# GpSimd adds the two key chunks of the exponentials, and the denominators' products read the sum

## The edit

The six buffers of exponentials become one tile, so that two neighbouring heads can be read in one instruction. A new buffer holds the sums of four heads. After the clips of each odd head GpSimd adds chunk 0 and chunk 1 of that head and the one before, once the denominators of the group before have been formed. The denominators' products read the sums: 4 in place of 8 for each group. The scratch for GpSimd's DMA descriptors is set to 8192 bytes.

```diff
-        ex = [sb(work, f"exp{i}", [P, KT, S]) for i in range(NEX)]
+        exs = sb(work, "exp", [P, NEX, KT, S])
+        ex = [exs[:, i] for i in range(NEX)]
+        es = sb(work, "exp_sum", [P, 4, S])
...
-                    for k in range(KT):
-                        for q in range(4):
-                            last = mm(den[32 * q:32 * q + 32, :], sel[:, j % 2, :], ex[(H * c + 4 * j + q) % NEX][:, k, :],
-                                      start=(j % 2 == 0 and k == 0), stop=(j % 2 == 1 and k == KT - 1))
+                    need(pe, "exp_summed", NP * c + 2 * j + 2)
+                    for q in range(4):
+                        last = mm(den[32 * q:32 * q + 32, :], sel[:, j % 2, :], es[:, q, :], start=(j % 2 == 0), stop=(j % 2 == 1))
                     last.then_inc(sem("den_full"), 1)
...
                         last.then_inc(sem("clip_done"), 1)
+                    if cross and h % 2 == 1:
+                        need(pool, "clip_done", H * c + h + 1)
+                        need(pool, "den_full", 4 * c + h // 4)
+                        i = H * c + h - 1
+                        nc.gpsimd.tensor_tensor(es[:, i % 4:i % 4 + 2, :], exs[:, i % NEX:i % NEX + 2, 0, :],
+                                                exs[:, i % NEX:i % NEX + 2, 1, :], ALU.add).then_inc(sem("exp_summed"), 1)
...
-    nc = _bacc.Bacc("TRN2", target_bir_lowering=False, num_devices=1)
+    nc = _bacc.Bacc("TRN2", target_bir_lowering=False, num_devices=1, dynamic_dma_scratch_size=8192)
```

## The program it belongs to

```python
q, k, v = (heads(q), heads(k), heads(v))
sim = jnp.einsum('bhid,bhjd->bhij', q, k) * SCALE
sim = jnp.where(mask[:, None, None, :], sim, max_neg)
sim = jnp.clip(sim, -5.0, 5.0)
attn = jax.nn.softmax(sim, axis=-1)
out = jnp.einsum('bhij,bhjd->bhid', attn, v)
```

## Baseline

| | before |
|---|---|
| median of 3 runs | 1623.71 us |
| lowest to highest | 1614.09 to 1628.48 us |
| the profiled execution's own time | 1613.51 us |
| its span | 1611.6 us |
| TensorE matmul busy | 1432.7 us (89%) |
| VectorE busy | 1102.0 us (68%) |
| ScalarE busy | 735.5 us (46%) |
| GpSimd busy | 708.1 us (44%) |
| chain that ended last | TensorE 54%, VectorE 15%, DMA 9%, GpSimd 6% |

### One profiled run, no edit

The page is one execution under the profiler, slowest core; times in us unless marked ns, Lnnn a source line. Parts: engine busy times, 40 slices in busy tenths (PEclk is TensorE's granted clock), DMA queues, the critical chain, the costliest instruction groups (busy, mean ns, idle before and its releaser), DMA issues.

```text
span 1611.6 us, 25722 instructions
## 1 busy us (share of the span) xinstructions
PE 1432.7 (89%) x9840; PEld 1014.8 (63%) x9840; DVE 1102.0 (68%) x1658; ACT 735.5 (46%) x1477; POOL 708.1 (44%) x978
## 2 busy tenths in 40 slices
PE   6987678999999999999999999999998978667998
PEld 3633456767675867676676768575867656355775
DVE  1202988787878787878888788777787851026567
ACT  2224345454545454545545454535464522314555
POOL 4300244554545564556455455645555553400024
PEclk9998789999999999999999999999999989879999
DMA  7334021312131322212121313232212212125314
GB/s 262 96 119 153 26 75 40 69 47 69 50 69 52 81 65 56 79 54 73 47 69 46 69 50 76 59 70 41 78 45 68 62 44 34 40 83 163 107 48 138
DMA packets 95625, 119.79 MB, mean 74 GB/s; under 512 B 13072, under 2 KB 79248, under 8 KB 95376
## 3 DMA queue, kind: packets, MB, share of 16 engines
q1 hardware_dynamic: 80624, 76.02, 18.0%
q0 software_dynamic: 12288, 33.57, 7.4%
q10 hardware_dynamic: 2592, 8.56, 1.6%
HBM read 103.42 MB, written 14.68 MB: 73 GB/s over the span
## 4 chain that ended last, share of the span: by engine, by line
PE 54%; DVE 15%; DMA 9%; POOL 6%; issue 6%; ACT 4%; another core or an unknown queue 4%; SPq 2%; DVEq 0%; POOLq 0%; ACTq 0%
PE proj_bank L366 24%; PE score_bank L366 18%; PE sim_bank L366 9%; DVE cand_val L951 4%; DVE cand_idx L952 4%; DMA kT<-den_scratch 3%; DVE x_sum L976 3%; POOL v_rows L1147 3%; POOL qT_heads L1193 2%; PE score_bank L645 2%; DMA den_scratch<-pos_onehot 2%; POOL exp L1176 2%; SPq L321 1%; DMA v_rows<-in_V,top_idx 1%
## 5 line engine op out<-in xcount | busy, mean ns | idle before, releaser
L1147 POOL DMA_INDIRECT v_rows<-in_V,top_idx x256 | 245.8, 960 | 308.8 <-DVE top_idx L966 228.7
L732 ACT COPY score_row<-score_bank 128x512 f32<-128x512 f32 x512 | 298.3, 591 | 174.4 <-PE score_bank L366 113.2
L951 DVE MAX8 cand_val<-score_row 128x8 f32<-128x2048 f32 x128 | 292.0, 2281 | 114.6 <-ACT score_row L732 73.4
L1176 POOL TENSOR_SCALAR exp<-exp,exp_bound 128x256 f32<-128x256 f32 x512 | 248.6, 504 | 215.7 <-ACT exp L769 215.6
L952 DVE FIND_INDEX8 cand_idx<-cand_val,score_row 128x8 uint32<-128x2048 f32 x128 | 292.5, 2285 | 0.0
L366 PE MATMUL score_bank<-keysT_hi,qT_hi 128*128 128x512 f32 x512 | 226.4, 442 | 26.0 <-ACT score_row L732 23.4
L366 PE MATMUL score_bank<-keysT_lo,qT_hi 128*128 128x512 f32 x512 | 207.2, 405 | 0.0
L366 PE MATMUL score_bank<-keysT_hi,qT_lo 128*128 128x512 f32 x512 | 206.5, 403 | 0.0
L769 ACT ACTIVATE exp<-sim_bank 128x512 f32<-128x512 f32 x256 | 139.1, 596 | 132.3 <-PE sim_bank L366 122.5
L366 PE MATMUL sim_bank<-qT_heads,kT 64*128 64x256 f32 x1024 | 151.3, 415 | 43.9 <-ACT exp L769 19.6
L976 DVE SCALAR_TENSOR_TENSOR x_sum<-v_rows,top_weight,x_sum 128x256 f32<-128x256 f32 x256 | 146.2, 571 | 32.9 <-DMA v_rows<-in_V,top_idx 23.9
(11 more groups left out here) (168 smaller groups left out, 2351.5 us busy)
## 6 DMA issues: line engine op xcount, KB each, us to landing
kT<-den_scratch SPq DMA_DIRECT2D x128, 128.0 KB
comp_stage<-in_comp SPq DMA_DIRECT2D x32, 256.0 KB, 3.7
x_tile<-x_scratch SPq DMA_DIRECT2D x64, 128.0 KB, 2.2
f_quad<-in_f SPq DMA_DIRECT2D x64, 128.0 KB, 2.7
stage<-in_KmT ACTq DMA_DIRECT2D x8, 512.0 KB, 4.5
xT_all_<-in_xT SPq DMA_DIRECT2D x4, 1024.0 KB, 9.8
xT_in<-in_xT SPq DMA_DIRECT2D x16, 256.0 KB
x_sum<-in_x SPq DMA_DIRECT2D x32, 128.0 KB, 2.1
```

The source lines that it names most:

```text
L732: nc.scalar.copy(srow[n // PER % 2][:, i * CB:(i + 1) * CB], scb[n % 3]).then_inc(sem("score_evac"), 1)
L951: own(nc.vector.max(cv[:, tile, cs], srow[g % 2][:, :]))
L1147: pool.indirect_dma_start(out=vg[:, k, :], out_offset=None, in_=V_rows, in_offset=bass.IndirectOffsetOnAxis(ap=i8[:, tile, k:k + 1], axis=0))\
L1176: last = nc.gpsimd.tensor_scalar(ex[i % NEX][:, k, :], ex[i % NEX][:, k, :], ub[:, k, c:c + 1], E_LO, ALU.min, ALU.max)
```

## Timing with the edit

New time over old: 1.0113, so slower.

The change made the kernel slower. The median of 10 runs is 1639.72 us (1633.12 to 1645.28) against 1621.27 us (1612.87 to 1629.0, 10 runs) for the kernel before on the same chip. The ratio is 1.0113, with a 95% interval of 1.0082 to 1.0143.

A forecast was written before the change was run, and what follows sets the result against it. The prediction took TensorE to bound the steady turns: 32 us saved on denominators' products, less 3 us for last-sum waits, gives 29 us, less a little for VectorE's and gathers' waits, 27 us; so 1597 us, range 1584 to 1615 us.

The forecast's parts named there:

- What TensorE saves: Denominators' products on TensorE: halved passes remove 0.50 us four times a turn, 2.0 us a turn, 32 us over sixteen turns.
- The adds' own time, and GpSimd as the limit: GpSimd's sums of 128x512: 1.3 us each; with clips GpSimd needs 3.1 us of a pair's 3.7 us, so it fits.
- The forecast of 3 us for the wait on the last sum of a turn: Denominators' products at a turn's end wait for GpSimd's last sum: 0.2 us a turn, 3 us in all.
- The way in which the prediction saw the time end slower: GpSimd's add takes 2.4 us and paces the heads, about 1659 us; chance of slower by over 1% was 0.08.
- what it adds is on GpSimd, off the path ... and nothing more: Eight sums a turn on otherwise idle GpSimd cost the path only 3 us in all, besides a little for VectorE's and gathers' waits.

## Afterwards

### Why the prediction was wrong

The prediction was 1597 us, 27 us faster, with a range of 1584 to 1615 us. Measured were 1639.72 us, 18 us more than before (1621.27 us): the direction was wrong, and the time is above even the high end.

**The main cause.** GpSimd's adds make VectorE slower, VectorE's reciprocal of the first eight heads comes late, and TensorE waits for it. In the kernel after TensorE is idle for 34.7 us for that reciprocal, where it never waited for it before, and VectorE, with the same instructions, is busy for 1142.4 us in place of 1102.0 us. The adds by themselves, with TensorE's products as they were and the sums unread, made the kernel 1.9% slower (1641.95 against 1611.31 us). The halved products by themselves, with no adds, made it 1.2% faster (1590.29 us). With the change whole and the reciprocal moved some 7 us ahead in VectorE's order, into a buffer of its own, it took 1587.74 us, 1.2% faster than before; the wait for the reciprocal was gone while VectorE was as slow as in the change (busy 1152.8 us). Not all of the adds' cost goes this way: with the reciprocal ahead in both, the kernel with the adds alone took 1611.96 us and the one without 1604.88 us, 0.4 to 0.7% more, and what makes that up stays open.

**What TensorE saves.** The prediction took 32 us, by 0.50 us for each group of four heads. That TensorE would save held; the term was too large. A group of eight passes took 0.57 to 0.64 us, not 0.50, so its busy time fell by 24.9 us in the profile after, and the halved products alone brought about 19 us (1.2%, between 0.5% and 1.9%).

**The adds' own time, and GpSimd as the limit.** The step said 1.3 us a sum, and that GpSimd would have room for it. This held: 1.295 us in the mean, and with the reciprocal ahead a GpSimd with all its adds left the kernel faster than before. The forecast of 3 us for the wait on the last sum of a turn also held, 3.5 us in 12 waits, eight of them at the last group of a turn and four in the last two turns. The way in which the prediction saw the time end slower (an add of 2.4 us, GpSimd pacing the heads) wasn't the one that came.

**The step that failed: "what it adds is on GpSimd, off the path ... and nothing more".** It counted the adds against GpSimd's own idle time only and left out what they do to the engine beside it. A step of the weighted sum of retrieved rows (128x256, two inputs in SBUF) that begins during an add takes 1.4 to 1.5 us in place of 0.5 to 0.6 and ends 0.28 us behind the add; a scaling of 128x8 elements that takes 0.23 us took 1.06 us and ended with the add. The adds also push a subtraction that GpSimd always had into the weighted sum: 12 of its 256 steps begin in it, where before one did. VectorE's search over 128x2048 scores isn't touched (2.28 us in both). The Trainium skill, "SBUF — State Buffer", section "SBUF: two separate sides", states the rule: VectorE and GpSimd share one pair of ports by an exclusive lock, held for a whole instruction, for VectorE's operations in a two-port mode or with two inputs in SBUF, the latter only against a GpSimd operation that reads SBUF. The trace agrees: the steps that begin in an add end just behind it, and with memsets, which only write, in place of the adds, all 39 steps of the weighted sum that began in a memset and in nothing else took 0.48 to 0.49 us, as beside an idle GpSimd.

The sign stood in the trace of the kernel before: the weighted sum's steps had a median of 0.485 us and a longest of 1.62 us, the scaling 0.23 and 2.41 us, each of the long ones begun during a two-input operation of GpSimd. The prediction saw that a two-input add beside a busy VectorE could be slow, but put that price on GpSimd's side alone.

**What was not looked at: how much VectorE had in hand.** Its busy share is 68% over the span, which reads like ample room. But it works in order, and the reciprocal stands behind the weighted sum, a search and the merge. In the turn looked at it ended 0.83 us ahead of the products of the next four heads, which overwrite the denominators that it reads. The stretched steps took 2.2 us more for the eight steps of the weighted sum and 0.8 us more for the scaling ahead of them, and TensorE stood for 2.63 us.

**Why a wait of some 2.6 us a turn cost more than itself.** In the turn looked at TensorE had a mean granted clock of 0.57 for 4 us after the wait, and the next eight passes, the products of queries and keys, took 2.01 us in place of 1.06. So it was, at 0.57 to 0.68, after nine of the 13 waits; after four the clock stayed at 1.00. Over the profiled execution, TensorE's idle time grew by 26.3 us, and its passes other than the denominators' by 15.0 us, against 24.9 us saved in the denominators' products: the 16.4 us by which the span grew.

### What to carry to other kernels

Work moved to an idle GpSimd isn't free when VectorE runs at the same time on SBUF data: count its duration also against each VectorE step with two SBUF inputs, and against small scalings, that can fall into it. Compare the median with the longest duration of such steps in the trace of before; a step that is sometimes three times as long is the warning. Ask also which of GpSimd's older operations the new work pushes into them. Then ask which VectorE result another engine waits for, and how far ahead of its use it ends in one turn's timeline; the busy share doesn't tell that. If it is tight, move that step ahead in VectorE's order first: here that turned a change of +1.1% into one of -1.2%, but the move by itself, without the change, already gave 0.7%.

### What the runs showed of the hardware

- A VectorE operation of 128x8 elements, 0.23 us, took 1.06 us when it began 0.33 us after the start of a GpSimd add of 128x512; it ended 0.04 us after the add. A two-input VectorE operation of 128x256, 0.485 us, took 1.37 to 1.50 us when it began in such an add. The wait was counted as busy time of VectorE, not as idle time, so no row of waits shows it; only the durations do.
- The same two-input VectorE operation took 0.48 to 0.49 us in all 39 cases in which it began in a GpSimd memset and in nothing else; the 128x8 operation took 0.38 to 0.45 us in its eleven.
- A GpSimd add of 128x512 in float32 takes 1.30 us, a memset of that size 0.53 us.
- Sixteen passes of 128*32 by 256 columns took 1.00 us, eight took 0.57 to 0.64 us: half the passes are not half the time.
